# A short convolution folded into its projection, in a fused Mamba, feed-forward, attention and MoE kernel

**Profiler page.** One profiled execution on the slowest core, in us unless ns is written; L12 is line 12 of the kernel. 1 busy time (PEld: TensorE's weight loads), 2 busy tenths in 40 slices (PEclk: granted clock), 3 DMA queues, 4 the chain that ended last, 5 costly groups with the idle time before them and its releaser, 6 DMA issues.

```text
span 651.5 us, 8495 instructions
## 1 busy us (share of the span) xinstructions
PE 409.1 (63%) x1867; PEld 272.1 (42%) x1868; DVE 453.6 (70%) x1008; ACT 234.0 (36%) x463; POOL 317.8 (49%) x271
## 2 busy tenths in 40 slices
PE   6454767666667255686048999999998989300000
PEld 3121222222222123465037888888886768200000
DVE  4988999999999979886972555555553425863424
ACT  3695334434332177532533344434342333000000
POOL 4506463645454044200727776666664540377774
PEclk9785888877877858695557999999998988755555
DMA  8970000000000040479105666666689995333342
GB/s 258 317 215 1 1 0 0 1 0 1 1 0 0 24 105 1 98 150 306 44 0 133 190 195 176 175 166 173 169 126 127 147 117 117 96 112 115 112 121 81
DMA packets 57866, 67.93 MB, mean 104 GB/s; under 512 B 6587, under 2 KB 51315, under 8 KB 57843
## 3 DMA queue, kind: packets, MB, share of 16 engines
q1 hardware_dynamic: 48306, 42.46, 21.9%
q0 software_dynamic: 9536, 25.20, 20.6%
HBM read 48.77 MB, written 18.87 MB: 104 GB/s over the span
## 4 chain that ended last, share of the span: by engine, by line
PE 36%; DVE 28%; POOL 12%; DMA 11%; issue 7%; ACT 4%; SPq 1%; POOLq 0%; DVEq 0%; PEldq 0%
PE ps L1189 10%; DVE big L472 10%; POOL w L365 9%; DMA y_dram<-area 8%; PE ps L1209 8%; PE ps L1016 4%; PE ps L1178 4%; DVE big L478 3%; POOL big L332 2%; PE ps L991 2%; DVE area L688 2%; PE ps L1202 2%; DMA wgate<-in_L_ffn_w_gate_dram 1%; DVE big L405 1%; PE ps L1107 1%
## 5 line engine op out<-in xcount | busy, mean ns | idle before, releaser
L359 POOL DMA_INDIRECT area<-xln_dram,g x128 | 121.4, 948 | 79.5 <-PE ps L1178 61.9
L332 POOL TENSOR_TENSOR big<-w,big 128x1024 f32<-128x1024 f32 x32 | 78.2, 2447 | 73.4 <-DVE big L472 51.6
L1189 PE MATMUL ps<-w,area 128*128 x512 | 109.0, 337 | 0.0
L472 DVE TENSOR_TENSOR_SCAN big<-big 128x1024 f32<-128x1024 f32 x32 | 101.0, 3155 | 3.7 <-POOL big L332 3.7
L1016 PE MATMUL ps<-big,ident 128*128 128x512 f32 x128 | 82.7, 782 | 30.0 <-DVE big L478 30.0
L703 DVE TENSOR_TENSOR area<-ps,area 128x96 f32<-128x96 f32 x128 | 32.8, 256 | 84.1 <-ACT area L914 84.0
L1209 PE MATMUL ps<-big,area 96*128 x256 | 86.6, 421 | 0.0
L365 POOL DMA_INDIRECT w<-y_dram,g x64 | 61.8, 966 | 46.9 <-DMA y_dram<-area 27.7
L1189 PEld LDWEIGHTS ps<-w,area 128*128 128x128 f32 x512 | 83.7, 197 | 0.6 <-issue 0.3
L908 ACT COPY area<-ps 128x256 f32<-128x256 f32 x128 | 47.7, 373 | 98.7 <-PE ps L1178 98.7
L715 DVE COPY area<-ps 128x256 f32<-128x256 f32 x128 | 53.6, 419 | 31.4 <-DMA y_dram<-area 30.1
(11 more groups left out here) (221 smaller groups left out, 601.6 us busy)
## 6 DMA issues: line engine op xcount, KB each, us to landing
y_dram<-area SPq DMA_DIRECT2D x128, 128.0 KB
w<-in_L_ffn_w_dram SPq DMA_DIRECT2D x16, 768.0 KB, 9.5
big<-in_L_ffn_w_dram SPq DMA_DIRECT2D x4, 1536.0 KB, 10.4
area<-in_L_ffn_w_dram SPq DMA_DIRECT2D x2, 1024.0 KB, 10.3
area<-xln_dram,g POOLq DMA_INDIRECT x128, 3.7
xt<-in_x_dram SPq DMA_DIRECT2D x1, 1024.0 KB, 6.0
xln_dram<-area SPq DMA_DIRECT2D x1, 1024.0 KB, 6.6
w<-y_dram,g POOLq DMA_INDIRECT x64, 2.8
```

What stands on the lines that cost most here:

```text
L332: pool.tensor_tensor(lb[2 + h], bsb[n % 2], du[:, h, :], ALU.mult).then_inc(s["dbu"], 1)
L359: pool.indirect_dma_start(g_buf[i % GATHERS], None, xln_dram, bass.IndirectOffsetOnAxis(ap=idx[:, i:i + 1], axis=0)).then_inc(gathered[i % ...
L472: v.tensor_tensor_scan(lb[4 + h], lb[h], lb[2 + h], 0.0, ALU.mult, ALU.add).then_inc(s["scan"], 1)
L1189: ins = pe.matmul(ps[:, 2 + n % 2, 0:I2], gT_buf[n % 2][:, k * P:(k + 1) * P], w13[:, bass.ds(e * (KH * I2) + k * I2, I2)], start=k == 0, ...
```

**Old kernel.**

- time before, median of 3 runs: 655.9 us (653.26 to 658.07)
- span of the profiled execution: 651.5 us
- TensorE matmul busy: 409.1 us (63%)
- VectorE busy: 453.6 us (70%)
- ScalarE busy: 234.0 us (36%)
- GpSimd busy: 317.8 us (49%)
- first product of the scan steps (line 332) starts at: 54.44 us
- convolution on VectorE (lines 402 and 405): 16.8 us of busy time, from 15.16 us to 33.7 us

**Reference program.**

```python
x = jnp.einsum('ed,bld->bel', in_proj_w, hidden_states)
xp = jnp.pad(x, ((0, 0), (0, 0), (DC - 1, 0)))
xc = jax.lax.conv_general_dilated(xp, conv_w[:, None, :], window_strides=(1,), padding='VALID', dimension_numbers=('NCH', 'OIH', 'NCH'), feature_group_count=DI)
u = jax.nn.silu(xc + conv_b[None, :, None])
x_dbl = jnp.einsum('ke,bel->bkl', x_proj_w, u)
...
delta = jax.nn.softplus(jnp.einsum('er,brl->bel', dt_proj_w, dt_lo) + dt_proj_b[None, :, None])
...
def _weight_quant(w):
    scale = 1.0 / jnp.clip(jnp.mean(jnp.abs(w)), EPS_SCALE)
    return jnp.clip(jnp.round(w * scale), -1, 1) / scale
```

**Modification.** The taps move into the weights. VectorE scales the projection weights by each tap (8 instructions of 128x128), TensorE turns these eight blocks, and the projection becomes four accumulating matmuls for each channel half and position half, over a context that is padded by three zero columns per sequence and read at four shifts. The convolution's bias goes into the silu, which reads PSUM. The copy of the projection and the tap instructions of VectorE are gone. ScalarE now runs both silus of the convolution, then the silus of z, then the weight sums; TensorE totals the sums after the product of B and C, and VectorE writes the scale after the additions of q and k, ahead of its part of the softplus.

```diff
@@ vector
+            v.wait_ge(loaded["proj"], 16 * 5)
+            v.wait_ge(loaded["vectors"], 16 * 10)
+            for h in range(NH):
+                for k in range(TAPS):
+                    ins = v.tensor_scalar(inw_tap[:, h, k, :], inw_raw[:, h, :], cw[:, h, k:k + 1], None, ALU.mult)
+                ins.then_inc(s["tapw"], 1)
             v.wait_ge(s["wT_ps"], 1)
-            v.tensor_copy(wT, bank(2)).then_inc(s["wT"], 1)
+            v.tensor_copy(wT[:, 256:512], ps[:, 2, 256:512]).then_inc(s["wT"], 1)
+            for h in range(NH):
+                v.wait_ge(s["tapT_ps"], h + 1)
+                v.tensor_copy(tapT[:, h, :, :].rearrange("p k c -> p (k c)"), bank(6 + h)).then_inc(s["tapT"], 1)
...
-            v.wait_ge(loaded["vectors"], 16 * 10)
-            for c in range(2):
-                for k in range(TAPS):
-                    for h in range(NH):
...
-                        if k == 0:
-                            ins = v.tensor_scalar(cv, src, w, cb[:, h:h + 1], ALU.mult, ALU.add)
-                        else:
-                            st.wait(prev[h])
-                            ins = v.scalar_tensor_tensor(out=cv, in0=src, scalar=w, in1=cv, op0=ALU.mult, op1=ALU.add)
...
-                if c == 0:
-                    v.wait_ge(s["sq"], 1)
-                    st.link(v.reciprocal(rstd, rstd))
-                    v.scalar_tensor_tensor(out=nbias, in0=mv[:, :, 0], scalar=-1.0, in1=rstd, op0=ALU.mult, op1=ALU.mult).then_inc(s["stats"], 1)
-                    v.wait_ge(s["wtot"], 1)
-                    st.link(v.tensor_scalar(wmean, ps[:, 4, 0:2], 1.0 / (FF * DM), 1e-5, ALU.mult, ALU.max))
-                    v.reciprocal(wscale, wmean).then_inc(s["wmean_ready"], 1)
-
+            v.wait_ge(s["sq"], 1)
+            st.link(v.reciprocal(rstd, rstd))
+            v.scalar_tensor_tensor(out=nbias, in0=mv[:, :, 0], scalar=-1.0, in1=rstd, op0=ALU.mult, op1=ALU.mult).then_inc(s["stats"], 1)
 
             for i, (dst, bias) in enumerate(((qT, bq), (kT[:, :], bk))):
                 v.wait_ge(s["qk_ps"], i + 1)
                 v.tensor_scalar(dst, bank(2 * i, 2), bias, None, ALU.add).then_inc(s["qk"], 1)
 
+            v.wait_ge(s["wtot"], 1)
+            st.link(v.tensor_scalar(wmean, ps[:, 3, 510:512], 1.0 / (FF * DM), 1e-5, ALU.mult, ALU.max))
+            v.reciprocal(wscale, wmean).then_inc(s["wmean_ready"], 1)
@@ scalar
             for i in range(2):
                 act.wait_ge(s["ctxT_ps"], i + 1)
-                act.copy(ctxT[:, 512 * i:512 * i + 512], bank(i)).then_inc(s["ctxT"], 1)
+                act.copy(ctxP[:, 2 * i:2 * i + 2, TAPS - 1:], bank(i).rearrange("p (b l) -> p b l", b=2)).then_inc(s["ctxT"], 1)
...
-            for h in range(NH):
-                act.wait_ge(s["xin_ps"], h + 1)
-                act.copy(xin[:, h, :, TAPS - 1:TAPS - 1 + L], bank(4 + 2 * h, 2).rearrange("p (b l) -> p b l", b=B)).then_inc(s["xin"], 1)
+            act.wait_ge(loaded["vectors"], 16 * 10)
+
+            def conv_silu(c):
+                for h in range(NH):
+                    act.wait_ge(s["conv_ps"], NH * c + h + 1)
+                    act.activation(u[:, h, 512 * c:512 * c + 512], bank(4 + 2 * h + c), ACT.Silu, bias=cb[:, h:h + 1]).then_inc(s["u_ready"], 1)
+
+            conv_silu(0)
+            conv_silu(1)
+            act.wait_ge(s["stats"], 2)
+            for t in range(NT):
+                b, h = t // LT, t % LT
+                act.activation(z[:, h, b * L:(b + 1) * L], xt[:, t, :], ACT.Silu, bias=nbias[:, t:t + 1], scale=rstd[:, t:t + 1]).then_inc(s["z_ready"], 1)
 
             act.wait_ge(loaded["ffn"], 16 * 4)
             for i, raw in enumerate((w1_raw, w2_raw)):
                 act.activation(big[:, 4096:6144], raw, ACT.Abs, accum_out=wsum[:, i:i + 1]).then_inc(s["wabs"], 1)
                 act.wait_ge(s["wabs"], i + 1)
...
@@ tensor
+            for h in range(NH):
+                pe.wait_ge(s["tapw"], h + 1)
+                for k in range(TAPS):
+                    ins = pe.transpose(ps[:, 6 + h, k * P:(k + 1) * P], inw_tap[:, h, k, :], ident[:])
+                ins.then_inc(s["tapT_ps"], 1)
...
+            def taps(h, c):
+                for k in range(TAPS):
+                    ins = pe.matmul(bank(4 + 2 * h + c), tapT[:, h, k, :], ctxP[:, 2 * c:2 * c + 2, k:k + L], start=k == 0, stop=k == TAPS - 1)
+                ins.then_inc(s["conv_ps"], 1)
+
             pe.wait_ge(s["ctxT"], 2)
-            pe.wait_ge(s["wT"], 1)
-            for h in range(NH):
-                for c in range(2):
-                    ins = pe.matmul(bank(4 + 2 * h + c), wT[:, h * P:(h + 1) * P], ctxT[:, c * 512:(c + 1) * 512], start=True, stop=True)
-                ins.then_inc(s["xin_ps"], 1)
+            pe.wait_ge(s["tapT"], 2)
+            for c in range(2):
+                for h in range(NH):
+                    taps(h, c)
...
-            pe.wait_ge(s["wabs"], 2)
-            pe.wait_ge(s["xin"], NH)
-            pe.matmul(ps[:, 4, 0:2], ones, wsum, start=True, stop=True).then_inc(s["wtot"], 1)
-            pe.wait_ge(s["wmean_ready"], 1)
-
             pe.wait_ge(s["dtxT"], 1)
-            pe.wait_ge(s["xin"], NH)
             for c in range(2):
                 pe.wait_ge(s["u_ready"], NH * (c + 1))
                 for h in range(NH):
...
             ins.then_inc(s["bc_ps"], 1)
 
             pe.wait_ge(s["qk"], 2)
+            pe.wait_ge(s["wabs"], 2)
+            pe.matmul(ps[:, 3, 510:512], ones, wsum, start=True, stop=True).then_inc(s["wtot"], 1)
+            pe.wait_ge(s["wmean_ready"], 1)
             for g in range(4):
                 pe.wait_ge(s["wquant"], g // 2 + 1)
```

More of the change, by code:

```diff
@@ L108, in mamba_ffn_attention_moe @@
         dt_raw = lb[1][:, 768:784].rearrange("p (h r) -> p h r", h=NH)
-        conv = [lb[2], lb[3]]
+        inw_tap = lb[2].rearrange("p (h k c) -> p h k c", h=NH, k=TAPS)
+        tapT = lb[3].rearrange("p (h k c) -> p h k c", h=NH, k=TAPS)
         w2e = big[0:I, :].rearrange("p (e d) -> p e d", e=E)
@@ L113, in mamba_ffn_attention_moe @@
         w2_raw = part(area, 2048, 2048)
-        xin = part(area, 4096, NH * B * (L + TAPS - 1)).rearrange("p (h b l) -> p h b l", h=NH, b=B)
+        ctxP = part(area, 4096, B * (L + TAPS - 1)).rearrange("p (b l) -> p b l", b=B)
         w1q, w2q = (b.bitcast(BF16) for b in bsb)
@@ L139, in mamba_ffn_attention_moe @@
         loaded = {n: sem("loaded_" + n) for n in ("ctx", "proj", "vectors", "x", "ffn", "g2", "w13", "w2e")}
-        names = ("consts ctxT_ps ctxT wT_ps wT dtxT_ps dtxT xin_ps xin conv u_ready qk_ps qk bc_ps bc_hi bc dpre_ps xabs relu eneg lnp delta_ready "
+        names = ("consts ctxT_ps ctxT wT_ps wT dtxT_ps dtxT tapw tapT_ps tapT conv_ps u_ready qk_ps qk bc_ps bc_hi bc dpre_ps xabs relu eneg lnp delta_ready "
                  "du_first du_ready z_ready bmat b_copied cmat dA dbu scan hc sequence_starts ysum y_ready yT_ps x1 "
@@ L296, in _ @@
             st.add(pool.memset(ones, 1.0))
-            st.add(pool.memset(xin[:, :, :, 0:TAPS - 1], 0.0))
+            st.add(pool.memset(ctxP[:, :, 0:TAPS - 1], 0.0))
             st.wait()
@@ L760, in _ @@
                 act.wait_ge(s["wabs"], i + 1)
-            act.wait_ge(loaded["vectors"], 16 * 10)
-            def conv_silu(c):
-                for h in range(NH):
[L765 to L774, removed]
             for c in range(2):
@@ L926, in _ @@
             pe.wait_ge(loaded["proj"], 16 * 5)
-            for i, w in enumerate((inw_raw[:, 0, :], inw_raw[:, 1, :], wq_raw, wk_raw)):
-                ins = pe.transpose(ps[:, 2, i * P:(i + 1) * P], w, ident[:])
+            for i, w in enumerate((wq_raw, wk_raw)):
+                ins = pe.transpose(ps[:, 2, (2 + i) * P:(3 + i) * P], w, ident[:])
             ins.then_inc(s["wT_ps"], 1)
+            for h in range(NH):
[3 more added lines that the diff above has]
+                ins.then_inc(s["tapT_ps"], 1)
             nx = DR + 2 * DS
@@ L951, in _ @@
                 for c in range(2):
-                    ins = pe.matmul(bank(2 * i + c), wT[:, (2 + i) * P:(3 + i) * P], ctxT[:, c * 512:(c + 1) * 512], start=True, stop=True)
+                    ins = pe.matmul(bank(2 * i + c), wT[:, (2 + i) * P:(3 + i) * P], ctxP[:, 2 * c:2 * c + 2, TAPS - 1:], start=True, stop=True)
                 ins.then_inc(s["qk_ps"], 1)
-            pe.wait_ge(s["wabs"], 2)
-            pe.wait_ge(s["xin"], NH)
-            pe.matmul(ps[:, 4, 0:2], ones, wsum, start=True, stop=True).then_inc(s["wtot"], 1)
-            pe.wait_ge(s["wmean_ready"], 1)
             pe.wait_ge(s["dtxT"], 1)
-            pe.wait_ge(s["xin"], NH)
             for c in range(2):
```

**Effect.** Slower: a run takes 2.8% more time than it did.

The kernel after took 672.56 us (median of 4 runs, 671.67 to 673.71), the kernel before 655.8 us (4 runs; the 655.9 us above is the median of three of them). The ratio is 1.028 with a 95% interval of 1.0236 to 1.0323, that is 15.5 to 21.2 us more. The profiled execution after spans 671.4 us, against 651.5 before.

A forecast was written before the change was run, and what follows sets the result against it. VectorE's taps bound before; TensorE's queue and VectorE's wait for the total would delay the scans 12 us, the stretch about 5 more: +17 us at most, +10 if small, +15 taken, giving 671 us, range 663 to 677.

The forecast's parts named there:

- Everything behind the scans' start shifts with it: From the first scan step, at 54.44 us before, work order is unchanged, so the shift was expected to reach the end in full.
- The taps cost TensorE 14 to 17 us, and B and C end 7 us later: On TensorE, sixteen f32 matmuls from about 19 us to near 35; B and C done near 50 us, against 43 before.
- VectorE waits for the total ahead of its softplus part: On VectorE, a wait until about 51 us, then both softplus halves; scans begin near 67 us, 12 us later.
- The quantising now falls on the softplus part and stretches it by about 5 us: GpSimd's 9 us of quantising fall on VectorE's softplus work and cost about 5 us more, judged by the taps' earlier stretch.
- +17 us the most: Upper end of the predicted added kernel time; +10 us if the stretch is small and TensorE stays at full clock.
- The sum of the terms without the stretch: Start of the scans before any GpSimd stretch: 51 + 3 + 13 = 67 us, called 12 us later.
- The way to the other side: Some later wait, hidden in the trace, has slack for the whole delay; time stays at 656 us (within 1%: chance 0.08).

**Why the prediction was right, and where a size was off.**

The main cause of the 17 us: the scans start 18.6 us later (73.05 against 54.44 us), 8.5 us of it by the taps in TensorE's queue and 10.15 by the late order of sums, total and scale on top of them. This comes from a kernel that has the taps on TensorE but the early order: its scans start at 62.90 us, and it takes 664.32 us. The split holds for this sequence only. With the convolution still on VectorE the late order cost 4.9 us of start (59.37), and the taps on TensorE then add 13.7: the late order takes the quantising off VectorE's taps, and that gain exists only where VectorE has taps.

- **Everything behind the scans' start shifts with it.** Right. The profiled executions' ends differ by 19.9 us and the medians by 16.8 us (15.5 to 21.2), with a shift of 18.6 at the start. With the taps on TensorE and the early order, and in the kernel after with the products of q, k and dtxT ahead of the taps, the interval of the time holds the shift of the start as well. With the late order alone it doesn't quite: a start 4.9 us later, a time 0.7 to 4.3 us longer. Why is open. Of the three kernels with work left out, whose outputs are others, two hold it (the quantising, or two taps, left out of the kernel after), and one doesn't (two taps left out beside the early order: a start 6.9 us later, a time 1.1 to 4.3 us longer).
- **The taps cost TensorE 14 to 17 us, and B and C end 7 us later.** Right: 15.30 us in the chain, and an end at 49.98 against 42.98 us. That TensorE's time arrives at the scans was shown by leaving eight of the sixteen matmuls out of the kernel after: the scans came forward by 6.6 us. Moving 4.7 us of other products out of the queue brought them forward by 4.9 us and the kernel to 668.42 us, but only 3.8 of that at the start of the softplus part, where ScalarE's exponential then came last; the rest was a shorter stretch. VectorE's convolution had cost 16.8 us of busy time; scaling the weights by the taps and copying them turned costs it 3.0 us. But the place of the convolution on the path was taken by a queue that is as long: with the early order the taps end at 35.2 us, against 33.7 before. Behind them now stand the products of dtxT, q and k and the first half of delta, which TensorE did ahead of or beside VectorE's taps before. So VectorE's softplus part starts 8.5 us later (46.46 against 37.91 us).
- **VectorE waits for the total ahead of its softplus part, which then begins at 51 us with both halves to do.** Right: 50.41 us. With the early order that part began at 46.46 us on the same TensorE work, 3.95 us earlier. Not all of it is the wait for the total: ScalarE's first exponential, for which that part waits too, ended at 48.76 us in the kernel after and at 46.43 with the early order, since in the kernel after ScalarE takes the sums first. So about 2.3 us come from the sums' place on ScalarE, on which the prediction had no term, and 1.6 us from the total.
- **The quantising now falls on the softplus part and stretches it by about 5 us.** The mechanism was right and the term too small. Beside the early scale the part lasts 6.72 us, in after 12.91: 6.2 us. With only the quantising left out it lasts 6.50 us, which gives 6.4. I had called +17 us the most; the start's shift in the trace is 18.6, while the medians differ by 16.8. The sum of the terms without the stretch, called 12 us (its own terms, 51 + 3.2 + 13, give 12.8), is measured at 11.5 (a start at 65.91 us with the quantising left out). I had read the stretch off six instructions of the convolution that went from 4.06 to 9.03 us, 5 us more, but the two single-input instructions ahead of them had been stretched as well, from 1.00 to 2.65 us. Together that is 6.6 us for the same four passes, near the 6.2 to 6.4 us on the softplus part.
- **The way to the other side**, a later wait with slack for the delay, wasn't there: the scans' chain runs on without one.

How the stretch comes about can be read from the timeline of after. GpSimd's passes end at 52.92, 55.75, 58.67 and 60.96 us. The VectorE instructions beside them end at 53.99, 56.82, 59.21 and 62.03 us: the three with two inputs each 1.07 us behind the pass, where alone they take 1.22 to 1.25. So each of them seems to do nearly all its work after the pass, rather than at half speed beside it. And GpSimd waits in its turn: its second and third passes take 2.74 and 2.93 us, against 1.90 and 1.97 us with VectorE idle. The Trainium skill, "SBUF — State Buffer", section "SBUF: two separate sides", says that the port pair which VectorE (with two SBUF inputs, or in a two-port mode) and GpSimd share is an exclusive lock for a whole instruction. By that rule, the trace agrees: the ends 1.07 us behind each pass are what it would give.

The change as a whole was a trade in which VectorE was relieved of 16.8 us that lay between two waits, while the engine that received the work was the one whose in-order queue all later products stand in. The late order saved nothing in exchange: in the kernel with only the order changed, the taps ended 7.6 us earlier and the softplus still started 0.4 us later, since ScalarE then did the silus of z and the sums first.

**What to carry to other kernels.**

Work that moves to another engine should be priced by that engine's in-order queue, with all that stands behind it there, and not by the busy time that it leaves. A wait for a rarely needed scalar (here a weight scale) belongs where the waiting engines are idle anyway; put ahead of critical work, it costs once by the wait and again by the GpSimd passes that it sets off beside VectorE's instructions (here 1.6 and about 6.2 us; the sums that feed it cost another 2.3 on ScalarE). Before shortening a stage, follow what comes next on every engine: here, with the late order alone, 7.6 us won on VectorE were lost at once on ScalarE.

A small experiment can hide its own answer. Multiplying two taps in place of four moved the start of the scans by 1.6 us where a wait for the sums stood between the two position halves of the taps; without that wait the same cut moved it by 6.6 us.

**What the runs showed of the hardware.**

- Waiting is mutual between VectorE and GpSimd: VectorE's 1.23 us instructions became 2.8 us, and GpSimd's passes of 1.90 to 1.97 us (measured in the kernel with the early scale, VectorE idle) became 2.21 to 2.93 us. Even a one-input f32 instruction with an SBUF output was held: line 431 took 2.35 us beside a pass, 0.68 us without.
- The recorded clock and TensorE's pace can differ. In the kernel after, TensorE had stood idle for 9.1 us ahead of 16.6 us; the weight loads of the taps then came 0.86 us apart until 22.1 us and 0.43 us apart from 22.8 us on, with the granted clock recorded as 1.00 (the 2.4 GHz level) all the while. In the kernel with the early order and two taps left out, TensorE waited 3.7 us between the halves of the taps; the second half then took 5.38 us for eight instructions at a mean granted clock of 0.68, between the two levels, where with all taps sixteen took 7.12 us at 1.00.
